# Two-layer graph network: destination one-hots, gather indices and copies of the aggregation stage made by ScalarE, and VectorE's additions into one accumulator interleaved with other work

## Chip, cores and metric

One core of a Trainium2 chip. The metric is the device time of one execution in microseconds (us); runs of the kernel before give a median of 9343.24 us (9332.7 to 9353.0, three runs). The engines are called PE (TensorE), DVE (VectorE), ACT (ScalarE), POOL (GpSimd) and SP (SyncE, which here only issues DMAs).

## The reference, cut to what matters

12,500 nodes with 128 features, 212,500 edges sorted by destination (padded here to 1664 tiles of 128 edges). The first layer takes, for each node, the mean of its in-neighbours' features and of its out-neighbours' features:

```python
def _mean_aggregate(feats, seg_ids, num_segments):
    s = jax.ops.segment_sum(feats, seg_ids, num_segments=num_segments)
    cnt = jax.ops.segment_sum(jnp.ones((feats.shape[0],), feats.dtype), seg_ids, num_segments=num_segments)
    return s / jnp.maximum(cnt, 1.0)[:, None]
agg_s2d = _mean_aggregate(x[src], dst, n)
agg_d2s = _mean_aggregate(x[dst], src, n)
out = x @ W_self + b_self + 0.5 * (agg_s2d @ W_s2d + b_s2d) + 0.5 * (agg_d2s @ W_d2s + b_d2s)
x = _layernorm(x + out)
```

The second layer is attention over the same edges (q, k, v from a layer norm of x, a softmax over the edges of each destination, a sum of messages), a feed-forward part and a last layer norm. Only the first aggregation and the q, k, v that follow from it are touched here.

## The kernel before

The program runs in stages, each ended by a barrier of all engines. A table stage sorts out indices; `stage_slots` scatters one row per edge into a table in HBM, `slot_tab`, ordered by source block; `stage_sums`, the stage of this change, makes both sums and streams the first layer's node work behind them; `stage_attention` and `stage_collect` follow. All four long stages are loops of 104 turns (`TURNS`), and in each POOL issues 16 or so indirect DMAs a turn, one per tile of 128 edges.

In `stage_sums` one turn is four quads k = 0 to 3 of four tiles each. For each quad POOL gathers the 128 source rows of each tile into `xs` (`gather`, L1190, four buffers, so a gather waits for the sums of the quad four before: `summed`, and for its indices: `idx_set`). PE multiplies them with a one-hot matrix of the destinations, `hot` (`sums_of`, L1210, two buffers), four tiles into one PSUM bank. DVE adds the upper and the lower half of the result to two windows of `in_sum` in SBUF (`add`, L1319 and L1321), whose places are numbers that DVE's sequencer loads from a table.

In the first 98 turns there is slot work beside it: 18 tiles of `slot_tab` a turn, loaded by SP in two halves of nine tiles (`load`, L1128), in six groups of three. A group's one-hot `slot_hot` is made by DVE two groups ahead (`slot_spread`, L1331, three buffers), PE makes three products (`slot_sums`, L1220, three PSUM banks), and DVE adds each to a block of `out_sum` (`slot_add`, L1340). The groups are spread over the quads as (0, 1), (2), (3, 4), (5). Two tiles can go to the same block, so each of these additions waits until the one before is written; all 18 signal one counting semaphore. The blocks' numbers are loaded three at a time, ahead of each group (`load_steps`, L524), and the quads' windows eight at a time at the start of the turn.

From turn 8 on (`FIRST_LAG`) each turn also carries one block of 128 nodes through the first layer in a pipeline over four turns: counts and their reciprocals (DVE), means (ACT, L1275), transposes and first layer (PE), bias (DVE, L1355), two layer norms (moments and rescaling on DVE, the root on ACT), q, k, v (PE, L1251), their bias (DVE, L1367) and the stores (SP).

Each engine's order is that of the calls in its `turns`, and every engine works through it in order. DVE's turn is, for each quad: `index` for the quad three ahead (L1306: gather indices converted to integers), the slot work of the quad's groups, `add`, `spread` for the quad two ahead (L1311: `hot`), and the node parts of this quad. `slot_spread` of a half's first group first copies two columns of the loaded half away, `slot_low` and `slot_edge` (L1328, L1329), which `stage_collect` needs later. ACT has only five small activations a turn. A turn's loop body is written once (`Fori` at L1048, turns 12 to 96); turns 1 to 7 are another loop (L1044), turns 8 to 11 and 97 are unrolled, and turns 98 to 103 have no slot work.

## Time and profile before

| | |
|---|---|
| median of three runs | 9343.24 us |
| the profiled execution | 9342.85 us |
| its span (first to last instruction) | 9340.9 us |
| busy: PE, DVE, ACT, POOL | 5667.7, 5638.4, 1053.0, 6628.3 us |
| granted TensorE clock, mean | 0.697 |
| first and last gather of `stage_sums` | 2315.7 and 4903.0 us |
| gathers, scatters of the other long stages | 161.8 to 2302.2, 4944.1 to 7078.0, 7101.5 to 9299.6 us |

### The profile page before, as it was taken

The numbers are of one execution on the slowest core, as the hardware profiler recorded it, in microseconds if no ns is written. First come the engines' busy times: TensorE is split into PE (matmuls) and PEld (weight loads), VectorE is DVE, ScalarE is ACT, GpSimd is POOL, SyncE is SP. The second block draws the span as 40 slices with busy tenths as digits, with TensorE's granted clock in tenths as the row PEclk, the third lists the DMA queues.
The fourth block names the chain that finished last, engine by engine and source line by source line (L and its number), as shares of the span: only waits on it lengthen the run. The fifth ranks groups of instructions, "written<-read, shape, count | busy, mean of one in ns | idle before, by whom it ended". The sixth has DMA issues, their size and how long they took to land. (4 is left out here: it accounts for less than half of the span.)

```text
span 9340.9 us, 135926 instructions
## 1 busy us (share of the span) xinstructions
PE 5667.7 (61%) x27549; PEld 4912.5 (53%) x27550; DVE 5638.4 (60%) x18812; ACT 1053.0 (11%) x3242; POOL 6628.3 (71%) x6743
## 2 busy tenths in 40 slices
PE   4877777776656655556555556555554455555555
PEld 3766766775555555555543444444443454455454
DVE  6555555555766666666655776776775455555554
ACT  0111111111000000000001111111110011111111
POOL 3777777777766666666666777777776777777776
PEclk9667666665777777777767877777875556665565
DMA  7444454454443433444335666666663222222222
GB/s 187 132 132 132 132 133 131 133 132 116 107 107 105 108 105 106 107 107 107 106 87 135 157 157 159 156 157 158 157 156 92 55 58 58 58 58 58 58 58 50
DMA packets 1179153, 1052.50 MB, mean 113 GB/s; under 512 B 293987, under 2 KB 1016119, under 8 KB 1178311
## 3 DMA queue, kind: packets, MB, share of 16 engines
q1 hardware_dynamic: 963031, 601.02, 25.3%
q0 software_dynamic: 216064, 450.86, 18.5%
q8 instruction: 17, 0.28, 0.0%
q14 instruction: 41, 0.34, 0.0%
HBM read 762.42 MB, written 288.84 MB: 113 GB/s over the span
## 5 line engine op out<-in xcount | busy, mean ns | idle before, releaser
L1190 POOL DMA_INDIRECT a_xs<-x,a_gat_idx x1664 | 1676.0, 1007 | 924.7 <-DVE a_gat_idx L1306 503.6
L2150 POOL DMA_INDIRECT d_rows<-messages,d_idx x1728 | 1672.3, 968 | 549.4 <-issue 484.2
L894 POOL DMA_INDIRECT slot_tab<-p_rows,p_slot_idx x1664 | 1634.3, 982 | 521.4 <-issue 432.4
L1806 POOL DMA_INDIRECT b_qs<-q_tab,b_gat_idx x1664 | 1627.9, 978 | 512.2 <-issue 449.9
L2171 PE MATMUL d_sum_ps<-d_rows,d_hot 128*128 128x128 f32 x3456 | 786.8, 401 | 844.2 <-DMA d_rows<-messages,d_idx 738.7
L1220 PE MATMUL a_slot_ps<-a_slots,a_slot_hot 128*128 128x132 f32 x3528 | 744.7, 366 | 805.7 <-DVE a_slot_hot L1331 776.5
L1824 PE MATMUL b_kv_ps<-b_win,b_hot_t 128*128 128x256 f32 x3328 | 1118.6, 506 | 179.8 <-DVE b_hot_t L1937 169.2
L2171 PEld LDWEIGHTS d_sum_ps<-d_rows,d_hot 128*128 128x128 f32 x3456 | 692.8, 298 | 926.9 <-issue 489.5
L1220 PEld LDWEIGHTS a_slot_ps<-a_slots,a_slot_hot 128*128 128x128 f32 x3528 | 649.9, 267 | 876.6 <-DVE a_slot_hot L1331 443.7
L2276 DVE TENSOR_TENSOR s_work<-s_work,d_sum_ps 128x128 f32 x1728 | 496.4, 287 | 1001.3 <-PE d_sum_ps L2171 770.9
L1824 PEld LDWEIGHTS b_kv_ps<-b_win,b_hot_t 128*128 128x128 f32 x3328 | 854.7, 265 | 389.2 <-DVE b_hot_t L1937 186.7
L622 PE MATMUL p_curv_ps<-p_wc,p_attr_t 128*128 128x8 f32 x3328 | 611.1, 312 | 434.7 <-DVE p_curv L628 433.5
L622 PEld LDWEIGHTS p_curv_ps<-p_wc,p_attr_t 128*128 128x128 f32 x3328 | 594.8, 268 | 509.0 <-issue 507.1
L913 PE MATMUL p_xd_ps<-a_sums,p_hot_t 128*128 x3328 | 739.4, 393 | 0.0
L1210 PE MATMUL a_sum_ps<-a_xs,a_hot 128*128 128x132 f32 x3328 | 683.7, 373 | 44.5 <-issue 40.5
L1210 PEld LDWEIGHTS a_sum_ps<-a_xs,a_hot 128*128 128x128 f32 x3328 | 653.7, 285 | 76.7 <-issue 46.0
L1944 DVE TENSOR_TENSOR b_prod<-b_kv_ps,b_qs 128x512 f32<-128x512 f32 x416 | 287.8, 692 | 624.8 <-issue 343.7
L913 PEld LDWEIGHTS p_xd_ps<-a_sums,p_hot_t 128*128 128x128 f32 x3328 | 656.8, 293 | 0.0
L1340 DVE TENSOR_TENSOR a_sums<-a_sums,a_slot_ps 128x132 f32 x1764 | 513.7, 291 | 193.7 <-DVE a_sums L1340 184.2
L988 DVE TENSOR_SCALAR p_slot_idx<-p_slot 128x4 int32<-128x4 f32 x416 | 77.8, 187 | 834.5 <-DMA slot_tab<-p_rows,p_slot_idx 834.0
L979 DVE SCALAR_TENSOR_TENSOR p_junk<-iota,e_block,p_based 128x98 f32<-128x98 f32 x1664 | 437.8, 320 | 58.4 <-DVE e_base L975 0.2
L1866 ACT ACTIVATE b_vd<-b_kv_ps 128x512 f32<-128x512 f32 x416 | 248.4, 597 | 1712.0 <-DVE b_message L1967 1485.9
(234 smaller groups left out, 8196.7 us busy)
## 6 DMA issues: line engine op xcount, KB each, us to landing
a_slots<-slot_tab SPq DMA_DIRECT2D x196, 594.0 KB
p_attr_t<-edge_attr SPq DMA_DIRECT2D x416, 256.0 KB, 2.8
messages<-b_message SPq DMA_DIRECT2D x416, 256.0 KB, 2.5
p_rel<-rel_rows SPq DMA_DIRECT2D x416, 128.0 KB
b_rel<-rel_rows SPq DMA_DIRECT2D x416, 128.0 KB, 4.0
b_win<-kv_win SPq DMA_DIRECT2D x416, 128.0 KB, 3.9
d_rows<-messages,d_idx POOLq DMA_INDIRECT x1728
slot_tab<-p_rows,p_slot_idx POOLq DMA_INDIRECT x1664
```

The source lines that it names most:

```text
L622: ins = pe.matmul(self.ps[:, u, :], self.attr_t[:, i, u, :], self.wc[:], start=True, stop=True)
L894: pool.indirect_dma_start(sh.slot_tab, bass.IndirectOffsetOnAxis(ap=slot_idx[:, k, u:u + 1], axis=0), rows[:, k, u, :], None).then_inc(sca ...
L913: ins = pe.matmul(xd_ps[k % 2][:, u, :], hot_t[:, k % 2, u * P:(u + 1) * P], x_win[:, bass.ds(half, 1), :], start=True, stop=True)
L1190: pool.indirect_dma_start(xs[:, k, u, 0:D], None, x, bass.IndirectOffsetOnAxis(ap=gat_idx[:, k, u:u + 1], axis=0)).then_inc(gathered[k], 16)
L1210: ins = pe.matmul(sum_ps[k % 2][:, 0:ROW], hot[:, k % 2, u, :], xs[:, k, u, :], start=(u == 0), stop=(u == QUAD - 1))
L1220: ins = pe.matmul(slot_ps[g % 3][:, u, :], slot_hot[:, g % 3, u, :], slots[:, g // per_half, g % per_half * TRIPLE + u, :], start=True, st ...
L1340: dve.tensor_tensor(to, to, slot_ps[g % 3][:, u, :], ALU.add)\
L1806: pool.indirect_dma_start(qs[:, k % 4, u, :], None, sh.q_tab, bass.IndirectOffsetOnAxis(ap=gat_idx[:, k % 4, u:u + 1], axis=0)).then_inc(g ...
L1824: ins = pe.matmul(kv_ps[k % 2][:, u, :], hot_t[:, k % 2, u * P:(u + 1) * P], win[:, k % 4, :], start=True, stop=True)
L2150: pool.indirect_dma_start(rows[:, k, u, :], None, sh.messages, bass.IndirectOffsetOnAxis(ap=idx[:, k, u:u + 1], axis=0)).then_inc(gathered ...
L2171: ins = pe.matmul(sum_ps[k][:, u, :], hot[:, k, u, :], rows[:, k, u, :], start=True, stop=True)
L2276: dve.tensor_tensor(to, to, sum_ps[k][:, u, :], ALU.add).then_inc(added[k * QUAD + u].sem, 1)
```

## The change

1. ACT makes the gather indices (`index`) and the destination one-hots (`spread`) in DVE's place. A one-hot is now made in two steps: four activations give |iota - rel| of 128 columns each into a new tile `dist`, and one of 512 columns gives relu(1 - dist). The values are the same, 1 or 0.
2. ACT copies `slot_low` and `slot_edge` (`keep`), after the one-hots of quads 1 and 3 and in the turn in which the half is used, where before they were copied with the half's first one-hot, two groups ahead of its products. SP's reload of a half waits for this copy as well (`slots_kept`).
3. The two biases are added by PE with a product of one row (`ones[0:1]` by the bias's row) into the same bank, and ACT copies the banks out (`first_out`, `qkv_copy`) where DVE added.
4. Each of the 18 slot additions has a semaphore of its own, and DVE alternates them with one-hots, counts and the two window additions (`add_low`, `add_high`, which now signal each other too). The blocks' numbers are loaded six, three, six and three at a time, at the start of each quad.

```diff
+        idx_set, gathered, dist_set, hot_set, summed, low_added, sum_added = (sc.sem_each(n, SLOTS) for n in (
+            "idx_set", "gathered", "dist_set", "hot_set", "summed", "low_added", "sum_added"))
+        slots_in, slots_kept = (sc.sem_each(n, 2) for n in ("slots_in", "slots_kept"))
         slot_hot_set, slot_summed = (sc.sem_each(n, GROUPS) for n in ("slot_hot_set", "slot_summed"))
-        slot_added = sc.sem_counted("slot_added", GROUP_TURN)
+        slot_added = sc.sem_each("slot_added", GROUP_TURN)
...
@@ -1125,6 +1127,7 @@
         def _(sp):
             def load(it, d, h):
                 wait(sp, slot_summed[(h + 1) * per_half - 1], it.before(d))
+                wait(sp, slots_kept[h], it.before(d))
                 sp.dma_start(slots[:, h], sh.slot_tab[slot_rows(it, d, h), :].rearrange("(u p) c -> p u c", p=P))\
                     .then_inc(slots_in[h], 16)
...
@@ -1235,8 +1238,8 @@
 
                 wait(pe, norm_t_out, it.before(d - 1))
                 for i in range(3):
-                    ins = pe.matmul(mid_ps[:, 0, :], turned[:, i, :], w_first[:, i, :], start=(i == 0), stop=(i == 2))
-                ins.then_inc(first_made, 1)
+                    pe.matmul(mid_ps[:, 0, :], turned[:, i, :], w_first[:, i, :], start=(i == 0), stop=False)
+                pe.matmul(mid_ps[:, 0, :], ones[0:1, :], b_all[0:1, :], start=False, stop=True).then_inc(first_made, 1)
 
...
@@ -1248,7 +1251,8 @@
             def qkv(it, d):
                 wait(pe, norm_t_out, it.after(d))
                 wait(pe, qkv_set, it.before(d))
-                pe.matmul(qkv_ps[:], normed_t[:], w_qkv[:], start=True, stop=True).then_inc(qkv_made, 1)
+                pe.matmul(qkv_ps[:], normed_t[:], w_qkv[:], start=True, stop=False)
+                pe.matmul(qkv_ps[:], ones[0:1, :], b_qkv[0:1], start=False, stop=True).then_inc(qkv_made, 1)
...
         @block.scalar
         def _(act):
-            act.wait_ge(made, n_made)
+            def index(it, d, k):
+                wait(act, gathered[k], it.before(d, 16 * QUAD))
+                act.activation(gat_idx[:, k, :], sh.src_cols[:, quad_tiles(it, d, k)], ACT.Copy).then_inc(idx_set[k], 1)
+
+            def spread(it, d, k):
+
+                wait(act, *freed(hot_set, k, 1, it, d))
+                for u in range(QUAD):
+                    ins = act.activation(dist[:, u, :], sh.iota[:], ACT.Abs, scale=-1.0,
+                                         bias=sh.rel_cols[:, quad_tile(it, d, k, u)])
+                ins.then_inc(dist_set[k], 1)
+                wait(act, dist_set[k], it.after(d))
+                wait(act, *freed(summed, k, 2, it, d))
+                act.activation(hot[:, k % 2], dist[:], ACT.Relu, scale=-1.0, bias=ones[:, 0:1]).then_inc(hot_set[k], 1)
+
+            def keep(it, h):
+                at = slot_tiles(it, 0, h)
+                wait(act, slots_in[h], it.after(0, 16))
+                act.activation(sh.slot_low[:, at], slots[:, h, :, D + 1], ACT.Copy)
+                act.activation(sh.slot_edge[:, at], slots[:, h, :, D + 2], ACT.Relu).then_inc(slots_kept[h], 1)
...
+            def first_out(it, d):
+                wait(act, first_made, it.after(d))
+                wait(act, y_set[0], it.before(d))
+                act.activation(first[:], mid_ps[:, 0, :], ACT.Copy).then_inc(first_set[0].sem, 1)
...
+            def qkv_copy(it, d):
+                wait(act, qkv_made, it.after(d))
+                wait(act, q_stored, it.before(d, 16))
+                wait(act, kv_stored, it.before(d, 48))
+                act.activation(qkv_out[:], qkv_ps[:], ACT.Copy).then_inc(qkv_set, 1)
...
             def turns(it, slot_work, more, bp, sums):
...
+                last = isinstance(it.q, int) and it.q == TURNS - 1
+                for k in range(SLOTS):
+                    if sums:
+                        go_ahead(it, last, k, index, 3)
+                        go_ahead(it, last, k, spread, 2)
+                    if slot_work and k % 2:
+                        keep(it, k // 2)
+                    if bp and k == 0:
+                        at_block(bp, lambda it, d: norm2.roots(act, eps, it, d), -2)
+                        at_block(bp, first_out, -1)
+                        at_block(bp, qkv_copy, -3)
+                    if bp and k == 1:
+                        at_block(bp, means)
+                    if bp and k == 2:
+                        at_block(bp, lambda it, d: norm1.roots(act, eps, it, d), -1)
+                    if bp and k == 3:
+                        at_block(bp, turned_out)
+                        at_block(bp, normed_out, -2)
+            act.wait_ge(ready, 3)
+            start_ahead(act, index, 3)
+            start_ahead(act, spread, 2)
+            act.wait_ge(made, n_made)
+            run_sum_blocks(act, turns, dict(dmas=(0, 1), several=((16 * QUAD, 0), (16 * QUAD, 1))),
+                           counts=(-3, -2, -1, 1), dmas=(-3,), several=((48, -3),))
...
-            def add(it, k, low, high):
+            dve.memset(ones[:], 1.0).then_inc(ready, 1)
+
+            def add_low(it, k, low):
                 wait(dve, summed[k], it.after())
+                wait(dve, *freed(low_added, k, 1, it))
+                to = in_sum[0:HALF, bass.ds(low, 1), :].rearrange("p o c -> p (o c)")
+                dve.tensor_tensor(to, to, sum_ps[k % 2][0:HALF, 0:ROW], ALU.add).then_inc(low_added[k], 1)
+
+            def add_high(it, k, high):
                 wait(dve, *freed(sum_added, k, 1, it))
-                to = in_sum[0:HALF, bass.ds(low, 1), :].rearrange("p o c -> p (o c)")
-                dve.tensor_tensor(to, to, sum_ps[k % 2][0:HALF, 0:ROW], ALU.add)
                 to = in_sum[HALF:P, bass.ds(high, 1), :].rearrange("p o c -> p (o c)")
                 dve.tensor_tensor(to, to, sum_ps[k % 2][HALF:P, 0:ROW], ALU.add).then_inc(sum_added[k], 1)
...
                     wait(dve, slots_in[h], it.after(d, 16))
-                    at = slot_tiles(it, d, h)
-                    dve.tensor_scalar(sh.slot_low[:, at], slots[:, h, :, D + 1], 0.0, None, ALU.add)
-                    dve.tensor_scalar(sh.slot_edge[:, at], slots[:, h, :, D + 2], 0.0, None, ALU.max)
...
-            def slot_add(it, g, blocks):
+            def slot_add(it, g, u, block):
                 wait(dve, slot_summed[g], it.after())
-                for u in range(TRIPLE):
-                    wait(dve, *freed(slot_added, g * TRIPLE + u, 1, it))
-                    to = out_sum[:, bass.ds(blocks[u], 1), :].rearrange("p o c -> p (o c)")
-                    dve.tensor_tensor(to, to, slot_ps[g % 3][:, u, :], ALU.add)\
-                        .then_inc(slot_added[g * TRIPLE + u].sem, 1)
+                wait(dve, *freed(slot_added, g * TRIPLE + u, 1, it))
+                to = out_sum[:, bass.ds(block, 1), :].rearrange("p o c -> p (o c)")
+                dve.tensor_tensor(to, to, slot_ps[g % 3][:, u, :], ALU.add).then_inc(slot_added[g * TRIPLE + u], 1)
...
-            def qkv_sum(it, d):
-                wait(dve, qkv_made, it.after(d))
-                wait(dve, q_stored, it.before(d, 16))
-                wait(dve, kv_stored, it.before(d, 48))
-                dve.tensor_tensor(qkv_out[:], qkv_ps[:], b_qkv[:], ALU.add).then_inc(qkv_set, 1)
...
+            def slots_ahead(it, g, more):
+                d, gg = (g + 2) // GROUPS, (g + 2) % GROUPS
+                if more or not d:
+                    slot_spread(it, d, gg)
+
+            def slot_blocks(it, k):
+                first = GROUPS_AT[k][0] * TRIPLE
+                n = len(GROUPS_AT[k]) * TRIPLE
+                t = it.q * GROUP_TURN + first
+                return load_steps(nc, dve, sh.slot_block, slice(t, t + n) if isinstance(it.q, int) else bass.ds(t, n),
+                                  BLOCKS - 1)
...
             def turns(it, slot_work, more, bp, sums):
-                last = isinstance(it.q, int) and it.q == TURNS - 1
                 if sums:
                     windows = load_quads(nc, dve, sh.quad_blocks, it, BLOCKS - 1)
                 for k in range(SLOTS):
-                    if sums:
-                        go_ahead(it, last, k, index, 3)
+                    two = len(GROUPS_AT[k]) == 2
+                    g = GROUPS_AT[k][0]
                     if slot_work:
-                        for g in GROUPS_AT[k]:
-                            t = it.q * GROUP_TURN + g * TRIPLE
-                            at = slice(t, t + TRIPLE) if isinstance(it.q, int) else bass.ds(t, TRIPLE)
-                            blocks = load_steps(nc, dve, sh.slot_block, at, BLOCKS - 1)
-                            d, gg = (g + 2) // GROUPS, (g + 2) % GROUPS
-                            if more or not d:
-                                slot_spread(it, d, gg)
-                            slot_add(it, g, blocks)
-                    if sums:
-                        add(it, k, *windows[2 * k:2 * k + 2])
-                        go_ahead(it, last, k, spread, 2)
+                        blocks = slot_blocks(it, k)
+                        slots_ahead(it, g, more)
+                        slot_add(it, g, 0, blocks[0])
+                        if two:
+                            slots_ahead(it, g + 1, more)
+                            slot_add(it, g, 1, blocks[1])
                     if bp and k == 0:
                         wait(dve, sum_added[SLOTS - 1], it.before() if sums else TURNS)
-                        wait(dve, slot_added[-1], it.before() if slot_work else SLOT_TILES)
+                        wait(dve, slot_added[-1], it.before() if slot_work else SLOT_TURNS)
                         at_block(bp, counts_of)
+                    if slot_work and two:
+                        slot_add(it, g, 2, blocks[2])
+                        slot_add(it, g + 1, 0, blocks[3])
+                    if sums:
+                        add_low(it, k, windows[2 * k])
+                    if slot_work:
+                        if two:
+                            slot_add(it, g + 1, 1, blocks[4])
+                        else:
+                            slot_add(it, g, 1, blocks[1])
+                    if sums:
+                        add_high(it, k, windows[2 * k + 1])
+                    if slot_work:
+                        if two:
+                            slot_add(it, g + 1, 2, blocks[5])
+                        else:
+                            slot_add(it, g, 2, blocks[2])
                     if bp and k == 1:
-                        at_block(bp, first_sum, -1)
+                        at_block(bp, lambda it, d: norm1.moments(dve, it, d), -1)
                         at_block(bp, lambda it, d: norm2.rescale(dve, it, d), -2)
-                        at_block(bp, qkv_sum, -3)
                     if bp and k == 3:
                         at_block(bp, y_of, -1)
-            start_ahead(dve, index, 3)
-            start_ahead(dve, spread, 2)
...
-            run_sum_blocks(dve, turns, dict(dmas=(0, 1, 2), several=((16 * QUAD, 0), (16 * QUAD, 1), (16 * QUAD, 2))),
-                           counts=(-3, -2, -1, 1), dmas=(-3, -1), several=((48, -3),))
+            run_sum_blocks(dve, turns, dict(dmas=(0, 1, 2)), counts=(-3, -2, -1, 1), dmas=(-1,))
...
```

DVE, the loop body of turns 12 to 96, end of quad 0's slot work before the change (`a_slot_ps1` is group 1's bank, `a_sum_ps0` the quad's sums, ISA a register operation of the sequencer):

```order
L524 TENSOR_LOAD slot_block
L141 REGISTER_ALU
L1328 ISA
L1328 TENSOR_SCALAR slot_low<-a_slots 128x9
L1329 REGISTER_ALU
L1329 TENSOR_SCALAR slot_edge<-a_slots 128x9
L1331 TENSOR_TENSOR a_slot_hot<-iota,a_slots 128x384
L1340 ISA
L1340 TENSOR_TENSOR a_sums<-a_sums,a_slot_ps1 128x132
L141 REGISTER_ALU
L1340 ISA
L1340 TENSOR_TENSOR a_sums<-a_sums,a_slot_ps1 128x132
```

The same place after the change, from the reciprocal of the counts to the next quad's load:

```order
L1389 RECIPROCAL a_inv<-a_count 128x2
L1380 ISA
L1380 TENSOR_TENSOR a_sums<-a_sums,a_slot_ps0 128x132
L1380 ISA
L1380 TENSOR_TENSOR a_sums<-a_sums,a_slot_ps1 128x132
L1360 ISA
L1360 TENSOR_TENSOR a_sums<-a_sums,a_sum_ps0 64x132
L1380 ISA
L1380 TENSOR_TENSOR a_sums<-a_sums,a_slot_ps1 128x132
L1365 ISA
L1365 TENSOR_TENSOR a_sums<-a_sums,a_sum_ps0 64x132
L1380 ISA
```

The register operation per addition (L141) is gone, the copies and the load have left the middle of the quad, and a window addition stands between two slot additions.

DVE, the start of the loop body after the change:

```order
L1048 UNCONDITIONAL_BRANCH
L1048 ISA
L524 TENSOR_LOAD quad_blocks
L524 ISA
L524 TENSOR_LOAD slot_block
L1372 TENSOR_TENSOR a_slot_hot<-iota,a_slots 128x384
```

Before, the conversion of a gather index stood between the two loads; now nothing does, and the second one loads six numbers in place of three.

## Rows read from the trace of the kernel before

**Rows 1.** Windows: PE, PEld, DVE, ACT, POOL busy us (instructions), clock, DMA share, GB/s.
```profile
2619.50:4770.80 2151.30, 1278.20 (x6720) 1169.18 (x6720) 1408.17 (x4788) 162.65 (x504) 1366.15 (x1346) 0.74 0.40 106
2384.60:2504.90 120.30, 76.12 (x410) 69.68 (x410) 83.74 (x264) 0.00 (x0) 91.05 (x97) 0.76 0.44 113
2504.90:2594.20 89.30, 59.65 (x322) 54.28 (x320) 64.04 (x217) 7.82 (x20) 67.16 (x69) 0.71 0.44 114
160.00:2303.00 2143.00, 1660.06 (x9970) 1493.06 (x9969) 1223.70 (x5814) 288.58 (x831) 1634.09 (x1664) 0.66 0.49 131
```
**Rows 2.** DVE's sequencer by line: ns min/median/max, first and last start in us.
```profile
L1048 DVEq ALU_OP  x85: 45/45/45, 2619.5 to 4770.8; - x85
L524 DVEq TENSOR_LOAD <-slot_block x1020: 721/732/964, 2348.0 to 9308.2; - x170
L524 DVEq TENSOR_LOAD <-quad_blocks x104: 1823/1832/1929, 2346.1 to 4890.9; - x104
```
**Rows 3.** Waits, 2400 to 4780 us: total us, times, longest.
```profile
PE a_slot_ps L1220 <- DVE a_slot_hot L1331: 758.8, 288, 4.4
POOL a_xs L1190 <- DVE a_gat_idx L1306: 468.3, 347, 2.1
DVE a_sums L1340 <- DVE a_sums L1340: 177.2, 1136, 0.2
```
**Rows 4.** Timeline of DVE in one turn: start, duration, idle before it and what ended it.
```profile
4209.99 0.17 DVE L1306 TENSOR_SCALAR a_gat_idx<-src_cols 128x4 int32 x1 [2.40 <-issue]
4210.88 0.56 DVE L1331 TENSOR_TENSOR a_slot_hot<-iota,a_slots 128x384 f32<-128x384 f32 x1 [0.72 <-issue]
...
4213.46 0.17 DVE L1328 TENSOR_SCALAR slot_low<-a_slots 128x9 f32 x1 [0.80 <-issue]
...
4213.66 0.55 DVE L1331 TENSOR_TENSOR a_slot_hot<-iota,a_slots 128x384 f32<-128x384 f32 x1
...
4220.88 0.29 DVE L1355 TENSOR_TENSOR a_first<-a_mid_ps,a_b_all 128x128 f32<-128x128 f32 x1
...
4222.33 0.55 DVE L1367 TENSOR_TENSOR a_qkv_out<-a_qkv_ps,a_b_qkv 128x384 f32<-128x384 f32 x1
4222.79 0.16 DVE L1306 TENSOR_SCALAR a_gat_idx<-src_cols 128x4 int32 x1
4223.35 0.56 DVE L1331 TENSOR_TENSOR a_slot_hot<-iota,a_slots 128x384 f32<-128x384 f32 x1 [0.39 <-issue]
...
4228.20 0.69 DVE L1311 TENSOR_TENSOR a_hot<-iota,rel_cols 128x512 f32<-128x512 f32 x1
4228.81 0.16 DVE L1306 TENSOR_SCALAR a_gat_idx<-src_cols 128x4 int32 x1
4228.90 0.56 DVE L1331 TENSOR_TENSOR a_slot_hot<-iota,a_slots 128x384 f32<-128x384 f32 x1
```
**Rows 5.** POOL by line, 2384 to 2505 us: busy us, mean ns, idle before.
```profile
L1190 POOL DMA_INDIRECT a_xs<-x,a_gat_idx x97 | 92.1, 949 | 29.6 <-issue 25.9 <-DVE a_gat_idx L1306 3.7
```
**Rows 6.** ACT by line and form, whole span.
```profile
L1866 ACT ACTIVATE b_vd<-b_kv_ps 128x512 f32<-128x512 f32 x416 | 248.4, 597 | 1712.0 <-DVE b_message L1967 1485.9 <-PE b_kv_ps L1824 226.1
L944 ACT ACTIVATE p_rows<-e_tail 128x8 f32 x408 | 85.6, 210 | 1807.3 <-DMA slot_tab<-p_rows,p_slot_idx 1807.3
L1275 ACT ACTIVATE a_terms<-a_sums,a_inv 128x128 f32 x90 | 36.1, 401 | 791.6 <-DVE a_inv L1350 791.6
```
**Rows 7.** PE by line and form, 2619.5 to 4770.8 us.
```profile
L1238 PE MATMUL a_mid_ps<-a_w_first,a_turned 128*128 128x128 f32 x504 | 69.9, 275 | 0.0
L1251 PE MATMUL a_qkv_ps<-a_w_qkv,a_normed_t 128*128 128x384 f32 x168 | 68.1, 487 | 0.0
```
**Rows 8.** Timeline of SP, one reload of a half, and windows of 0.5 us behind it (columns of rows 1).
```profile
4213.38 0.38 SPq L1128 DMA_DIRECT2D a_slots<-slot_tab  x1
4216.50:4217.00 0.50, 0.00 (x0) 0.00 (x0) 0.41 (x5) 0.00 (x0) 0.00 (x0) 0.50 1.09 347
4217.50:4218.00 0.50, 0.00 (x0) 0.00 (x0) 0.18 (x1) 0.27 (x1) 0.07 (x1) 0.50 0.00 0
```

30 lines of the change are left out of this document (4 added, 26 removed).

## The prediction

> **What bounds the kernel now.** I read the windows of the stages first. In turns 12 to 96 of the aggregation stage no engine is busy all the time: of 2151.3 us DVE is busy 1408, POOL 1366 and PE 1278 [rows 1]. DVE's loop counter is stepped 85 times between 2619.5 and 4770.8 us [rows 2], so a turn takes 2151.3 / 84 = 25.61 us. In turns 2 to 7, where no node block runs along, six turns fill 120.3 us [rows 1], 20.05 each.
>
> Second, who waits. POOL waits 468 us for DVE's gather indices and PE 759 us for DVE's slot one-hots, while the only wait of DVE that another recorded instruction ends is for its own previous addition, 177 us [rows 3]. Third, DVE's timeline: its other gaps are put down to "issue", and they stand where its sequencer loads numbers [rows 4]: a load of three takes 0.73 us, one of eight 1.83 us [rows 2]. So DVE, sequencer and datapath together, fills the 25.61 us, though it is busy for 16.8. POOL is the next bound: in the early turns a gather takes 949 ns and 0.305 us pass before each [rows 5], 16 x 1.254 = 20.05 us a turn.
>
> **The change on DVE, per turn of 25.61 us.** I take the distance from one start to the next, since neighbours overlap.
> - Destination one-hots gone: 4228.20 to 4228.81 is 0.61 us [rows 4], four times: 2.44.
> - Gather indices gone: the first stands in the open with 0.17, the others take about 0.1 (4228.81 to 4228.90) [rows 4]: 0.5.
> - `slot_low`, `slot_edge`: 4213.46 to 4213.66, 0.20, twice: 0.40 [rows 4].
> - First layer's bias 0.29 and q, k, v's bias 0.46 (4222.33 to 4222.79) [rows 4]: 0.75.
> - Waits of an addition for the one before: 177.2 us in 1136 times, 0.156 each [rows 3], 12 a turn. In the new order three pairs of slot additions are still neighbours (one in quad 0, two in quad 2), so nine go: 1.4. The semaphore of its own for each takes no time away by itself; it removes register operations of the sequencer, which I count as nothing, since additions follow each other by the wait and not by them.
> - Loads of numbers. Before, the open gaps are 2.40 and 0.72 at the turn's start, 0.80, 0.72, 0.39 and 0.80 later, and none where a one-hot of 0.69 us ran ahead (4228.90) [rows 4]: 5.83. A load of six isn't in the trace. Its bounds are the loads of three and of eight, 0.73 and 1.83 [rows 2]; in proportion it is 1.39, which I take. At the start the two loads now stand together: 2.40 - 1.83 = 0.57 for the loop, 1.83 and 1.39 make 3.79. The loads of three of quads 1 and 3 leave 0.80 each, that of six in quad 2 1.1 behind a short instruction. Sum 6.49: 0.66 more than before. With the bounds for the two loads of six it is 0.7 less or 1.5 more.
>
> 25.61 - 2.44 - 0.5 - 0.40 - 0.75 - 1.4 + 0.66 = **20.8 us**, between 19.4 and 21.7 by the bounds.
>
> **What is added elsewhere.** ACT is busy 162.65 / 84 = 1.9 us a turn [rows 1]. It gets 4 index copies and 4 column copies at no more than 0.21 (the 128x8 copy), 16 activations of 128 columns at 0.40 (`a_terms`, also with an operand per partition), 4 one-hots and 2 bank copies at about 0.60 (the 512-column copy) [rows 6]: 1.7 + 6.4 + 3.6, in all 13.6 us. That lies beside 20.8 us. What is queued behind each wait of ACT: the relu of quad k+2 waits for the products of quad k, and behind it stand the node parts and the next index. The index of quad k+3 is needed only when POOL has issued the three quads between, some 15 us, so ACT does not hold POOL. If this cover were gone, the 16 activations alone would be 6.4 us a turn.
>
> PE gets two products of one row. Their nearest rows are the full ones of the same width, two passes each: 2 x 0.275 and 2 x 0.487 [rows 7], 1.5 us, more than nothing. PE is busy 1278.2 / 84 = 15.2 us of 25.6, so 16.7 of 20.8 after. POOL loses its waits for indices and falls to its own pace, 20.05; the slower DVE decides. SP's reload of a slot half is late next: it now waits for ACT's copies, which stand behind the relu that waits for quad 1's products (quad 3's for the second half).
>
> I add 0.2 us for small waits where PE is at the lower clock and DVE follows it: a turn of **21.0 us**.
>
> **Sum.** 85 loop turns and turn 97 gain 4.61 each, 396.5 us. Turns 8 to 11 take 89.3 / 4 = 22.3 us [rows 1] and come to about 21.0: 5.2. Turns 0 to 7 are at POOL's pace already and turns 98 to 103 have no slot work: nothing. 9342.85 - 401.7 = 8941 us. The profiled execution is 0.4 us from the median, so the forecast of the median is **8940**. A tenth of a microsecond per turn is 8.6 us of it.
>
> **Rivals.**
> 1. *POOL is the bound.* If the load of six is cheaper or hides, DVE falls below 20.05 to 20.2 and POOL's pace shows: 86 x 5.4 + 8 = 472, 8871 us. For it: both estimates are within 4%, and POOL did run at this pace in turns 2 to 7 [rows 1, 5]. Against: it needs half of the new loads to vanish.
> 2. *PE is the bound at a lower clock.* The granted clock is 0.74 in the loop, that is 48% of the time at 2.4 GHz and the rest at 1.2 GHz [rows 1]. At 2.4 GHz alone PE would need 16.7 x 0.74 = 12.4 us a turn, at 1.2 GHz alone 24.7. It equals 21.0 at a mean of 0.59, and at 0.55 the turn is 22.5 us: 86 x 3.1 = 267, 9076 us. For it: PE's slack shrinks, and in the scatter stage, where PE is busy 1660 of 2143 us, the clock is only 0.66 [rows 1]. Against: that stage still turns in 20.6 us (2143 / 104). The Trainium skill, "TensorE: Matmul & The Clock Gate", Part 1, says that the throttled clock is the default and that activity releases it. By that rule a PE with fewer gaps is granted more, this rival falls away and the time is that of the forecast or of rival 1; here the busier scatter stage has 0.66 and the loop with its gaps 0.74 [rows 1], which does not bear it out.
> 3. *Slower: the reload of the slot half closes a loop.* Before, a reload is issued at 4213.38 and its traffic is through between 4217.0 and 4217.5, 3.9 us later [rows 8], and DVE takes the half up only two quads on, without a wait [rows 3]. After the change the copies of the half end some 1.3 us after quad 1's products (0.6 and two times 0.2, and a wait), and the data is there at 5.3 us. DVE begins with quad 1's windows 1.0 to 2.6 us after those products (PE at the lower clock or not, my estimate from the order) and comes to the half's one-hot 4.4 us later, so it wants it at 5.4 to 7 us. The slack is 0 to 1.6 us. The turn is 25.6 again, and beyond that the kernel slower, from a landing of about 9 to 10 us on; at 11 us the turn would be 26.3 to 27.9, in the middle 1.5 more than now, 86 x 1.5 = 129, 9472 us. Against: nothing else on SP's queue grows, and the traffic in the loop is 106 GB/s against 347 at the reload's peak [rows 1, 8].
> 4. *No change: ACT's one-hots lie on the path.* On DVE a quad's one-hot takes 0.61 us, on ACT 4 x 0.31 to 0.40 and 0.60, about 2.0 [rows 4, 6]. If each quad waits for it, 4 x (2.0 - 0.61) = 5.5 us a turn come back, a little more than the 4.6 that are gained: with what overlaps about 25.6 again, 9340. The Trainium skill, "ScalarE: Activation LUTs", Rules for kernel authors, says to use VectorE and not ScalarE for relu, max, add; by that rule alone this is the outcome. Against: the one-hots are made two quads ahead, some 10 us before PE needs them.
>
> **Chances.** The forecast (DVE's path, a turn of 20.4 to 21.8) 0.58; rival 1 0.17; rival 2 0.18; rival 3 0.03; rival 4 0.03; the rest is unknown. Faster or slower by 0.2% (19 us) is about what a measurement can tell from no change. Faster takes the first three cases and some of the rest, 0.95; same 0.02, slower 0.03. The range goes from rival 1 with a little room, 8862, to the middle of rival 2, 9090; the forecast's own range is 8890 to 9010.
>
> **What would show it.** The step of DVE's loop counter should fall from 25.61 to about 21.0 us. Right for the loads: one of six at 1.39 us, 3.8 us of idle DVE at the turn's start. Right for the additions: waits of one for another fall from 12 to 3 a turn. POOL should wait for indices no more, or only a little. ACT should be busy 12 to 14 us a turn, PE 16 to 17 at a clock near 0.74. Rival 1 shows as DVE waiting for products whose rows came late, rival 2 as DVE waiting for PE at 0.50, rival 3 as DVE or PE waiting for the load of `a_slots`, rival 4 as PE waiting for `a_hot` from ACT. The prediction is wrong if a turn is outside 20.0 to 22.7 us, or if another stage's time moves by more than a few microseconds.

## The result and the profile after

The kernel with the change takes **8899.11 us** (median of 4 runs, 8895.11 to 8909.33), the kernel before 9342.47 in the same job: a ratio of **0.953** (95% interval 0.951 to 0.954). The forecast was 8940 with a range of 8862 to 9090. The profiled execution took 8895.11 us, its span is 8893.5.

First the windows from POOL's first gather of the stage to the loop, of the loop, and from the stage's last gather to the next stage's first. Columns as in [rows 1].

```profile
core 0: us, PE busy (x) PEld busy (x) DVE busy (x) ACT busy (x) POOL busy (x), PEclk, DMA share, GB/s
2316.70:2603.70 287.00, 164.51 (x965) 147.81 (x966) 162.37 (x472) 124.47 (x409) 207.37 (x214) 0.79 0.44 114
2603.70:4310.00 1706.30, 1224.18 (x7054) 1010.57 (x7052) 1006.58 (x3613) 872.39 (x3023) 1296.76 (x1344) 0.88 0.50 134
4443.20:4492.20 49.00, 28.52 (x66) 14.64 (x65) 9.54 (x44) 7.54 (x25) 1.23 (x3) 0.53 0.27 53
```

Second, DVE's sequencer: a loop turn takes (4310.0 - 2603.7) / 84 = **20.31 us**, where it was 25.61 [rows 2].

```profile
L1048 DVEq ALU_OP  x85: 45/45/45, 2603.7 to 4310.0; - x85
...
L524 DVEq TENSOR_LOAD <-slot_block x824: 723/948/1982, 2347.3 to 8861.3; - x165
```

The loads from `slot_block` are of three and of six numbers now; one of six lasts

```profile
L524 DVEq TENSOR_LOAD <-slot_block x1: 1383/1383/1383, 3621.3 to 3621.3; - x1
```

1.38 us; at the turn's start it stands behind the one of eight, 1.83. Third, the waits within the loop, and POOL's group of gathers there.

```profile
engine line waited for: us in total, times, longest us
...
DVE a_slot_hot L1372 <- issue: 524.0, 337, 3.9
POOL a_xs L1193 <- issue: 382.8, 1256, 0.3
...
DVE a_sums L1380 <- DVE a_sums L1380: 55.0, 247, 0.2
...
POOL a_xs L1193 <- ACT a_gat_idx L1276: 26.8, 88, 0.3
...
DVE a_sums L1360 <- PE a_sum_ps L1213: 20.9, 43, 1.6
...
DVE a_slot_hot L1372 <- DMA a_slots<-slot_tab: 9.8, 20, 1.1
```

```profile
line engine op names shapes xcount | busy us, mean ns | idle before us <-releasers
L1193 POOL DMA_INDIRECT a_xs<-x,a_gat_idx x1344 | 1297.0, 965 | 409.6 <-issue 382.8 <-ACT a_gat_idx L1276 26.8
```

POOL never stands for more than 0.3 us: 1297.0 busy and 409.6 between the gathers fill the 1706.3 us, and 16 x (0.965 + 0.305) = 20.32 us is the turn. POOL's wait for indices in the loop has fallen from 454.3 us to 26.8. DVE's wait for its own last addition is down from 1008 times in the loop, twelve a turn, to 247, three a turn. So POOL is the bound, which was rival 1; that DVE stands close behind is seen in its timeline (start, duration, and in brackets the idle time and its releaser).

```profile
start us, us, engine line op out<-in xcount [idle before <-releaser]
3602.87 0.56 DVE L1372 TENSOR_TENSOR a_slot_hot<-iota,a_slots 128x384 f32<-128x384 f32 x1 [3.78 <-issue]
3603.34 0.28 DVE L1380 TENSOR_TENSOR a_sums<-a_sums,a_slot_ps 128x132 f32 x1
...
3605.22 0.29 DVE L1380 TENSOR_TENSOR a_sums<-a_sums,a_slot_ps 128x132 f32 x1 [0.22 <-DVE a_sums L1380]
3605.44 0.28 DVE L1360 TENSOR_TENSOR a_sums<-a_sums,a_sum_ps 64x132 f32 x1
3605.73 0.29 DVE L1380 TENSOR_TENSOR a_sums<-a_sums,a_slot_ps 128x132 f32 x1
3606.05 0.29 DVE L1365 TENSOR_TENSOR a_sums<-a_sums,a_sum_ps 64x132 f32 x1
3606.38 0.29 DVE L1380 TENSOR_TENSOR a_sums<-a_sums,a_slot_ps 128x132 f32 x1
3607.15 0.56 DVE L1372 TENSOR_TENSOR a_slot_hot<-iota,a_slots 128x384 f32<-128x384 f32 x1 [0.47 <-issue]
...
3611.52 0.56 DVE L1372 TENSOR_TENSOR a_slot_hot<-iota,a_slots 128x384 f32<-128x384 f32 x1 [1.40 <-issue]
...
3615.62 0.56 DVE L1372 TENSOR_TENSOR a_slot_hot<-iota,a_slots 128x384 f32<-128x384 f32 x1 [0.47 <-issue]
...
3622.72 0.56 DVE L1372 TENSOR_TENSOR a_slot_hot<-iota,a_slots 128x384 f32<-128x384 f32 x1 [3.71 <-issue]
```

From 3602.87 to 3622.72 DVE takes 19.85 us with no wait for another engine. Its sequencer's stretches before quads 0 to 3 are 3.78, 0.47, 1.40 and 0.47 us, 6.12 in all. Over 83 turns in the timeline the shortest is 19.66, the median 20.29, the longest 21.6.

The balance of the profiled executions, 447.4 us of span: 445.0 in the loop (2151.3 to 1706.3), 16.8 from the first gather to the loop (303.8 to 287.0). Given back are 7.9 between the stage's last gather and the next stage's first (41.1 to 49.0), 1.0 from the loop's last turn to the last gather, and 5.5 in other stages and ahead of the first gather. Of these 5.5 the last stage has 6.1: from its first gather to the end of the span it takes 2245.5 us where it took 2239.4, with the same code, while the attention stage is 1.6 shorter. That lies within what this last stage does without any change to it: over the kernels below it takes 2237 to 2250 us, and 2270 once (e2).

These windows are cut by DVE's counter. By POOL's own gathers the same 460.8 us from the stage's first gather to its last lie as follows: turns 0 to 7 gain 2.8 us, turns 8 to 11 gain 1.1, the 86 turns 12 to 97 gain 452.8 (2150.5 to 1707.1 and 50.2 to 40.8), turns 98 to 103 gain 4.1.

### The profile page after: what moved, and what is told of

Read it like the earlier page. It is cut to its first block and busy times, and to the rows that moved or that the text cites. A ratio compares the mean times of both kernels' runs of the same rounds, so it can differ in the third digit from the quotient of the medians.

```text
span 8893.5 us, 140317 instructions
## 1 busy us (share of the span) xinstructions
PE 5630.9 (63%) x27941; PEld 4749.7 (53%) x27942; DVE 5149.7 (58%) x17393; ACT 1932.5 (22%) x6326; POOL 6563.7 (74%) x6743
## 5 line engine op out<-in xcount | busy, mean ns | idle before, releaser
L1193 POOL DMA_INDIRECT a_xs<-x,a_gat_idx x1664 | 1605.9, 965 | 534.3 <-issue 473.6
L2217 PE MATMUL d_sum_ps<-d_rows,d_hot 128*128 128x128 f32 x3456 | 813.3, 411 | 831.5 <-DMA d_rows<-messages,d_idx 730.1
L2217 PEld LDWEIGHTS d_sum_ps<-d_rows,d_hot 128*128 128x128 f32 x3456 | 715.2, 306 | 918.6 <-DVE s_work L2322 470.8
L1223 PE MATMUL a_slot_ps<-a_slots,a_slot_hot 128*128 128x132 f32 x3528 | 600.0, 318 | 294.8 <-DVE a_slot_hot L1372 274.0
L1213 PE MATMUL a_sum_ps<-a_xs,a_hot 128*128 128x132 f32 x3328 | 604.9, 339 | 211.1 <-issue 186.6
L1223 PEld LDWEIGHTS a_slot_ps<-a_slots,a_slot_hot 128*128 128x128 f32 x3528 | 525.8, 223 | 347.0 <-DVE a_slot_hot L1372 325.5
L1213 PEld LDWEIGHTS a_sum_ps<-a_xs,a_hot 128*128 128x128 f32 x3328 | 538.7, 243 | 299.4 <-issue 255.1
L1372 DVE TENSOR_TENSOR a_slot_hot<-iota,a_slots 128x384 f32<-128x384 f32 x588 | 328.3, 558 | 633.2 <-issue 598.1
```

The source lines that it names most:

```text
L1193: pool.indirect_dma_start(xs[:, k, u, 0:D], None, x, bass.IndirectOffsetOnAxis(ap=gat_idx[:, k, u:u + 1], axis=0)).then_inc(gathered[k], 16)
L1213: ins = pe.matmul(sum_ps[k % 2][:, 0:ROW], hot[:, k % 2, u, :], xs[:, k, u, :], start=(u == 0), stop=(u == QUAD - 1))
L1223: ins = pe.matmul(slot_ps[g % 3][:, u, :], slot_hot[:, g % 3, u, :], slots[:, g // per_half, g % per_half * TRIPLE + u, :], start=True, st ...
L2217: ins = pe.matmul(sum_ps[k][:, u, :], hot[:, k, u, :], rows[:, k, u, :], start=True, stop=True)
```

## Experiments

Every turn below is a loop turn, (last minus first start of DVE's loop counter) / 84, in us; "DVE busy" is its busy time per turn. "Gather" is the mean one in the loop, in us; where POOL does not wait, the gap between two stays 0.305 us. Turn, DVE busy, gather and clock come from one profiled execution of each kernel. The ratio is to the kernel before in the same job.

```
                     turn  DVE busy  gather  clock  median    ratio, 95% interval
before              25.61   16.8     1.016   0.74   9342.5
changed             20.31   12.0     0.965   0.88   8899.1   0.9527 (0.9510 to 0.9543)
e1_offload_only     22.19   12.8     0.959   0.78   9057.4   0.9682 (0.9668 to 0.9697)
e2_order_only       22.66   15.9     0.983   0.79   9118.2   0.9744 (0.9729 to 0.9759)
e3_counted          20.47   11.9     0.974   0.85   8909.8   0.9527 (0.9514 to 0.9540)
e4_bias_on_dve      20.54   12.8     0.978   0.87   8906.7   0.9524 (0.9511 to 0.9537)
e5_extra_load       20.29   12.0     0.963   0.87   8902.9   0.9526 (0.9512 to 0.9541)
e6_12_gathers       20.18   12.0     0.975   0.87   8834.5   0.9451 (0.9437 to 0.9466)
e7_hot_on_dve       21.22   14.3     0.991   0.85   8974.4   0.9607 (0.9593 to 0.9622)
e8_opening          20.54   12.8     0.978   0.86   8887.1   0.9509 (0.9496 to 0.9522)
e9_scalar_hot       20.58   12.7     0.949   0.85   8924.0   0.9532 (0.9518 to 0.9547)
e10_used_load       23.86   12.1     0.953   0.72   9209.2   0.9837 (0.9822 to 0.9852)
e11_open_keep_tail  20.46   12.0     0.974   0.87   8909.7   0.9515 (0.9502 to 0.9528)
e12_load_keep       21.81   12.0     0.972   0.80   9032.5   0.9661 (0.9645 to 0.9677)
```

### The two halves of the change

**e1_offload_only**: DVE's additions as before.

```diff
-        slot_added = sc.sem_each("slot_added", GROUP_TURN)
+        slot_added = sc.sem_counted("slot_added", GROUP_TURN)
...
+                        for g in GROUPS_AT[k]:
...
+                            slots_ahead(it, g, more)
+                            for u in range(TRIPLE):
+                                slot_add(it, g, u, blocks[u])
...
```

> ACT makes the destination one-hots, the indices, the copies and copies out the biased banks as in the changed kernel, while DVE's additions stand as before: three slot additions in a row on one counting semaphore, the two halves of a quad's sum in a row, numbers loaded by threes. Theory (DVE's path is a sum of its instructions, sequencer stretches and waits, and ACT's help takes 2.44 + 0.5 + 0.40 + 0.75 = 4.1 us of it): a turn of 21.5 us, POOL with some 1.2 us of waits a turn, 8985 us. Rival A (ACT's help alone suffices, the order of the additions gives nothing because POOL's pace of 20.3 us is reached anyway): turn 20.3, 8900 us. Rival B (the gain lies in the order and the semaphores): above 23 us a turn, over 9110 us.

Measured: 22.19 us. Two waits of the loop:

```profile
DVE a_slot_hot L1372 <- issue: 545.1, 504, 3.2
...
DVE a_sums L1380 <- DVE a_sums L1380: 155.6, 1007, 0.2
```

The theory's 21.5 missed by 0.7. The four terms hold in their sum, 4.09 us, but the stretches of the sequencer in the open are 545.1 / 84 = 6.49 us, where they were 5.83 [rows 4]: the destination one-hots had hidden 0.66 us of loads. 25.61 - 4.09 + 0.66 = 22.18. Rivals A and B both fall. The terms were not tried one by one here.

**e2_order_only**: one-hots, indices, copies and biases back on DVE.

```diff
-                    .then_inc(slot_added[g * TRIPLE + u].sem, 1)
+                    .then_inc(slot_added[g * TRIPLE + u], 1)
...
+                    if slot_work and two:
+                        slot_add(it, g, 2, blocks[2])
+                        slot_add(it, g + 1, 0, blocks[3])
+                    if sums:
+                        add_low(it, k, windows[2 * k])
...
```

> The kernel before with the new order of DVE's additions alone (a semaphore for each slot addition, slot additions alternating with the halves of the sums, loads of six, three, six, three numbers); one-hots, indices, copies and biases stay on DVE. By the terms of the prediction (9 waits fewer at 0.156, loads 0.66 more): a turn of 24.9 us, 9280 us. By what the changed kernel's trace leaves for this part (25.61 - 4.1 - 19.85 of DVE's free pace = 1.7 us): 23.9 us a turn, 9197 us. Rival (order gives nothing): 25.6 us, 9343 us.

Measured: 22.66 us, 2.95 less than before, more than either sum had it.

```profile
DVE a_slot_hot L1334 <- issue: 212.4, 237, 1.4
DVE a_gat_idx L1306 <- issue: 199.4, 84, 2.4
...
DVE a_sums L1342 <- DVE a_sums L1342: 54.5, 245, 0.2
```

The loads leave (212.4 + 199.4) / 84 = 4.90 us in the open, 0.93 less than before and not 0.66 more: with one-hots on DVE the four loads of six, three, six and three leave less in the open than the six of three. The other 2.02 us are the additions. The 2.02 is what remains when the loads are taken off. Nine waits of 0.156 are 1.4 of it; the rest is in the steps. DVE's timelines show it: in the old order (here that of e1)

```profile
3617.36 0.56 DVE L1372 TENSOR_TENSOR a_slot_hot<-iota,a_slots 128x384 f32<-128x384 f32 x1 [3.09 <-issue]
3617.95 0.29 DVE L1380 TENSOR_TENSOR a_sums<-a_sums,a_slot_ps 128x132 f32 x1
3618.39 0.29 DVE L1380 TENSOR_TENSOR a_sums<-a_sums,a_slot_ps 128x132 f32 x1 [0.15 <-DVE a_sums L1380]
```

a slot addition starts 0.59 us behind its one-hot and 0.45 behind the one before it; in the changed kernel's turn above it is 0.47 behind every one-hot, and 0.21 to 0.33 behind an instruction that is neither a one-hot nor a slot addition.

Both halves alone give 3.42 and 2.95 us, together 6.37, but the whole change 5.30. Of the 1.07 us between, 0.68 are loads: alone the halves change the open stretches by +0.66 and -0.93, together by 524.0 / 84 - 5.83 = +0.41. The rest is left to POOL, which stops the turn at its pace.

**e3_counted**: one counting semaphore for the slot additions again, order kept.

```diff
-        slot_added = sc.sem_each("slot_added", GROUP_TURN)
+        slot_added = sc.sem_counted("slot_added", GROUP_TURN)
...
-                dve.tensor_tensor(to, to, slot_ps[g % 3][:, u, :], ALU.add).then_inc(slot_added[g * TRIPLE + u], 1)
+                dve.tensor_tensor(to, to, slot_ps[g % 3][:, u, :], ALU.add).then_inc(slot_added[g * TRIPLE + u].sem, 1)
...
```

> The changed kernel with one counting semaphore for the slot additions again, order kept. Prediction's step (register operations of the sequencer count as nothing, DVE's path stays at 19.85 us and POOL's 20.3 decides): turn 20.3 us, 8899 us. Rival (they are on the path and make up the 0.95 us by which DVE came out shorter than worked out: a gap of 0.12 us in front of each addition that follows a one-hot, and the same at others): DVE's path 20.8 us, above POOL's, turn 20.8, 8940 us.

Measured: 20.47 us, which is 16 x (0.974 + 0.305), POOL's pace in that run. The ratio is that of the change, so with this order a semaphore for each addition gains nothing. But POOL's pace would hide a difference on DVE, and DVE's rows do show one: it waits 86.9 us (144 times) for the quads' products in this loop, against 20.9 us (43 times) in the changed kernel. Its own path is the shorter one here: a slot addition starts 0.45 us behind a neighbouring slot addition, where the changed kernel has 0.51 (three times a turn), and 0.24 us behind a quad's lower window addition, where it has 0.30 (four times), and the sequencer's open stretches are 507.1 us, where it has 524.0. By these numbers the own semaphores lengthen DVE's path by some 0.6 us a turn, my estimate.

### What decides the turn

**e4_bias_on_dve**: the two biases added on DVE, no one-row products, no bank copies on ACT.

```diff
-                pe.matmul(qkv_ps[:], normed_t[:], w_qkv[:], start=True, stop=False)
-                pe.matmul(qkv_ps[:], ones[0:1, :], b_qkv[0:1], start=False, stop=True).then_inc(qkv_made, 1)
+                pe.matmul(qkv_ps[:], normed_t[:], w_qkv[:], start=True, stop=True).then_inc(qkv_made, 1)
...
+                        at_block(bp, qkv_sum, -3)
...
```

> The changed kernel with the two bias additions on DVE as before, and without PE's products of one row and ACT's copies out of those banks. Theory (DVE's path 19.85 + 0.75 = 20.6 us, 0.3 above POOL's pace; the epilogue after the last gather gets its 8 us back): 85 x 0.3 - 8, 8915 us, turn 20.6, stretch from the last gather of the loop's stage to the first of the next 41 us. Rival A (POOL's pace still covers it): turn 20.3 and 8891 us. Rival B (PE is what bounds, and 1.5 us of products fewer a turn shorten it): turn below 20.2, under 8885 us.

Measured: 20.54 us, again 16 x (0.978 + 0.305). The stretch between the gathers of the two stages is 40.8 us (4471.3 to 4512.1), as expected. DVE is busy 0.8 us more a turn, but its sequencer's open stretches fall from 524.0 / 84 = 6.24 us to 479.2 / 84 = 5.70, so its path is only 0.3 us longer, and the turn 0.22. POOL again never waits for more than 0.3 us; it is the gathers that are longer, 0.978 us against 0.965. So in these two executions moving the biases to PE gives 19 us in the loop (1725.1 to 1706.3) and costs 8 behind it; the ratios, 0.9524 and 0.9527, show no difference.

**e5_extra_load**: a load of eight numbers at the end of DVE's turn.

```diff
+                    if slot_work and not isinstance(it.q, int) and k == 3:
+                        load_quads(nc, dve, sh.quad_blocks, it, BLOCKS - 1)
```

> The changed kernel with one more load of eight numbers, whose values nobody uses, at the end of each of DVE's loop turns. It takes 1.83 us of DVE's sequencer and touches no other engine. Theory (DVE's free pace is 19.85 us, POOL's 20.3 to 20.5 decides): DVE's path becomes 21.7 us and is the bound, the turn grows by only 1.2 to 1.4 us, +110 us, 9010 us. Rival A (DVE is the bound already): the whole 1.83 us shows, turn 22.2, 9055 us. Rival B (DVE has more than 1.8 us of room): turn 20.4, 8900 us.

The run tells nothing of this: its trace has 104 loads from `quad_blocks`, as many as the changed kernel, since a load whose values nobody uses doesn't stay in the program. It is a second run of the change (20.29 us, the same ratio).

**e6_12_gathers** leaves out the rows of every fourth tile.

```diff
-                for u in range(QUAD):
+                for u in range(QUAD - 1):
                     pool.indirect_dma_start(xs[:, k, u, 0:D], None, x, bass.IndirectOffsetOnAxis(
...
```

> The changed kernel with three gathers a quad instead of four, so that POOL issues 12 a turn and its pace falls from 20.3 to 15.3 us; the rows of every fourth tile are left out of the incoming sums (zeros stand in their place), all other work on PE, DVE and ACT stays. Theory (POOL is the bound in the loop, DVE is next): the loop turn comes to DVE's free pace, 19.85 us (19.7 to 20.0), 0.5 less; the turns without node block or slot work gain more, about 3 us in each of the first 8 and some 4 in each of the last 6; the epilogue is as it was: 8899 - 40 - 24 - 24 = 8811 us. Rival A (not POOL but PE or ACT's one-hots set the 20.3): turn 20.3 still. Rival B (DVE's order only looks like 19.85 because it is pulled along): turn well under 19.5.

Measured: 20.18 us, though POOL alone would need 15.4.

```profile
POOL a_xs L1193 <- ACT a_gat_idx L1276: 466.8, 244, 7.4
...
DVE a_slot_hot L1373 <- DMA a_slots<-slot_tab: 21.7, 35, 2.0
```

POOL now waits 466.8 us for indices, so it is no longer the bound, and the turn gains 0.13 us, not 0.5. DVE stands where it stood: its turn without POOL is 20.18 us on the mean, where the theory had 19.85. Its fastest turn is 19.57 us, most lie between 19.7 and 20.2, and 35 times it waits for the reload of a slot half, 21.7 us in all; ten turns with such a wait take 20.8 to 22.1. The 19.85 us of one turn was DVE's free pace, not its mean. **POOL's pace and DVE's own turn lie 0.1 us apart**; whoever shortens one alone gets next to nothing.

**e7_hot_on_dve**: ACT's `spread` removed, DVE's of before put back.

```diff
+                dve.tensor_tensor(hot[:, k % 2], sh.iota[:, None, :].to_broadcast([P, QUAD, P]),
+                                  sh.rel_cols[:, quad_tiles(it, d, k), None].to_broadcast([P, QUAD, P]),
+                                  ALU.is_equal).then_inc(hot_set[k], 1)
...
```

> The changed kernel with the destination one-hots back on DVE; indices, column copies and bank copies stay on ACT. Prediction's step (a one-hot costs DVE 0.61 us, four times): DVE's path 19.85 + 2.44 = 22.3 us, 9060 us. Theory after the first four runs (a one-hot in front of a number load hides part of it: the offload alone left 0.67 us of loads in the open that one-hots had covered): 22.3 - 0.7 = 21.6 us a turn, 9005 us. Rival (other work of ACT's, or POOL's pace, matters and the one-hots do not): turn 20.4, 8900 us.

Measured: 21.22 us. DVE is busy 2.3 us more a turn and its sequencer's open stretches are 433.6 / 84 = 5.16 us, 1.1 less. The one-hots are worth 0.9 us a turn in the changed kernel, not the 2.44 of their own length: loads hide behind them, and POOL takes what is left.

**e10_used_load**: the load again, its values used.

```diff
+                    if k == 3 and slot_work and not isinstance(it.q, int):
+                        windows = load_quads(nc, dve, sh.quad_blocks, it, BLOCKS - 1)
```

> The changed kernel with one more load of eight numbers at the head of quad 3 in DVE's loop turn, and this time the addition behind it uses the values, so it stays in the program: 1.83 us more of DVE's sequencer, nothing on another engine. Theory (POOL's 20.3 us decides, and DVE's own turn with the waits for the reload is 20.2 us, as the run with 12 gathers showed): turn 22.0 us, 9045 us. Older theory (DVE's free pace is 19.85 us, half a microsecond under POOL's): turn 21.7, 9015 us. Rival (DVE has room for it beside POOL): turn 20.3, 8899 us.

Measured: 23.86 us, 3.55 more for a load of 1.83. The theory had 22.0. Window and waits:

```profile
2615.30:4619.50 2004.20, 1487.10 (x7053) 1189.43 (x7052) 1014.63 (x3613) 873.00 (x3024) 1286.50 (x1350) 0.72 0.43 114
```

```profile
DVE a_slot_hot L1372 <- issue: 678.7, 336, 3.8
...
DVE a_slot_hot L1372 <- DMA a_slots<-slot_tab: 119.0, 83, 1.9
...
DVE a_sums L1360 <- PE a_sum_ps L1213: 45.0, 82, 0.7
```

Of DVE's turn, 119.0 / 84 = 1.42 us is now a wait for the reload, and 45.0 / 84 = 0.54 one for products. The open stretches are 8.08 us, 1.84 more. The clock is 0.72 where it was 0.88. By these waits it is the prediction's rival 3 (products, ACT's copies, SP's reload, DVE's one-hot); the next run tests it.

**e12_load_keep**: the same with ACT's column copies ahead of the one-hot.

```diff
+                    if slot_work and k % 2:
+                        keep(it, k // 2)
                     if sums:
                         go_ahead(it, last, k, index, 3)
                         go_ahead(it, last, k, spread, 2)
-                    if slot_work and k % 2:
-                        keep(it, k // 2)
...
```

> The run with the used extra load took 23.9 us a turn, not 22.0: DVE waited 1.42 us a turn for the reload of the slot halves and 0.54 for products, at a granted clock of 0.72. This kernel is the same, but ACT copies a half's two columns ahead of the one-hot that waits for the quad's products, so that SP's reload no longer hangs on those products. Theory (the closed loop of products, ACT's copies, reload and DVE's one-hot, prediction's rival 3, made the 1.42 us): the waits for the reload go, the turn is 22.4 us, or 22.0 if PE's clock rises with it, 9085 to 9050 us on a chip with 9345 before. Rival A (the reload is late because the traffic or PE's slot products are, not because of ACT's copies): 23.9 us, 9205 us. Rival B (the time moves into waits for products at the lower clock): 23.0 to 23.9 us.

Measured: 21.81 us, and no row of DVE waiting for the reload is left.

```profile
DVE a_slot_hot L1372 <- issue: 669.3, 336, 3.8
...
DVE a_sums L1360 <- PE a_sum_ps L1213: 7.4, 12, 0.7
```

So ACT's copies behind the products had closed the loop. 19.85 + 1.83 = 21.7 is what the free pace says. The clock came back from 0.72 to 0.80 with the shorter turn. One change to ACT's order took away the wait, part of the products' wait, and some of PE's slow clock; the three were not separated further.

### Why a gather's length differs between the kernels

Half of all gathers last 944 ns, but the mean of the loop goes from 0.949 to 1.016 us with the kernel. I set POOL's timeline beside DVE's, for five of the kernels. "One" is a slot one-hot or a destination one-hot on DVE, which read two operands from SBUF (in e9 one operand and a number per partition); the additions read one operand from PSUM.

```
                gathers of the loop that touch one        that touch none
                number  mean   over 1.005  longest     number  mean   longest
before            828   1.056     348       1.38         518   0.947   1.01
changed           471   1.003     110       1.33         873   0.942   1.01
e2_order_only     827   1.006     175       1.46         520   0.941   0.96
e7_hot_on_dve     828   1.019     245       1.46         523   0.943   0.98
e9_scalar_hot     538   0.955      48       1.07         813   0.947   1.01
```

A gather of over 1.005 us beside a one-hot ends 0.81 us (median of the 110 in the changed kernel) after that one-hot has ended, wherever that began: it stands until DVE is through. The moment decides: in the changed kernel's loop all 111 gathers that start 0.05 to 0.40 us after a one-hot last over 0.965 us, and none of the 119 that start up to 0.2 us ahead of one does. The Trainium skill, "SBUF — State Buffer", Who interferes with whom, says that a VectorE instruction with two SBUF inputs contends with a GpSimd one that reads SBUF, and that with at most one it doesn't, outside the 2-port modes, which `tensor_scalar` can enter. The rows agree for two inputs. The same section infers that a `tensor_tensor` does not hold up the descriptor generation of GpSimd's DMAs; these gathers are such DMAs and are held up by it, and the measurement decides.

**e9_scalar_hot** replaces the second SBUF operand by a number per partition. It changes a second thing with it: each one-hot becomes three instructions of a third of the length.

```diff
-                dve.tensor_tensor(slot_hot[:, g % 3], sh.iota[:, None, :].to_broadcast([P, TRIPLE, P]),
-                                  slots[:, h, u:u + TRIPLE, D + 1:D + 2].to_broadcast([P, TRIPLE, P]),
-                                  ALU.is_equal).then_inc(slot_hot_set[g], 1)
+                for i in range(TRIPLE):
+                    ins = dve.tensor_scalar(slot_hot[:, g % 3, i], sh.iota[:], slots[:, h, u + i, D + 1:D + 2], None,
+                                            ALU.is_equal)
+                ins.then_inc(slot_hot_set[g], 1)
```

> The changed kernel with each slot one-hot made by three instructions of 128 columns that compare the lane numbers with one number per partition, so that only one full operand is read from SBUF, where one instruction of 384 columns compared two. Theory (a gather on POOL is held up while DVE runs an instruction with two SBUF operands: in the changed kernel no gather outside such a one-hot lasts over 1.0 us, and 23% of those that touch one do): the mean gather of the loop falls from 0.965 to 0.94 us, though the same number of them touches a one-hot. DVE's part gets longer, by some 0.3 us a group or 1.8 a turn: turn 22.0, 9040 us. Rival (long gathers come from elsewhere and only happen beside one-hots, or from any DVE instruction that reads SBUF): the mean stays at 0.96 or rises.

Measured: the longest of 1664 gathers (min/median/max in ns), first in the changed kernel, then in this one:

```profile
L1193 POOL DMA_INDIRECT a_xs<-x,a_gat_idx x1664: 940/944/1335, 2316.7 to 4443.2; - x185
```

```profile
L1193 POOL DMA_INDIRECT a_xs<-x,a_gat_idx x1664: 941/947/1068, 2330.5 to 4468.1; - x185
```

The median is 3 ns higher in this job, whose kernel before took 9364 us; the mean of the loop fell to 0.949 all the same, and no gather lasts over 1.07 us. So it is DVE's one-hot that makes the long gathers, and its form that sets how long they are. That it is the second SBUF operand is not shown. Of the 49 gathers of the loop that still last over 1.005 us, 48 end 0.81 to 0.82 us after one of the new one-hots has ended, as the long ones did before. One of them (first DVE, then POOL):

```profile
4110.09 0.67 DVE L1373 TENSOR_SCALAR a_slot_hot<-iota,a_slots 128x128 f32<-128x128 f32 x3
```

```profile
4110.50 1.07 POOL L1193 DMA_INDIRECT a_xs<-x,a_gat_idx  x1 [0.30 <-issue]
```

4110.50 + 1.07 is 0.81 us behind 4110.09 + 0.67. And in the kernel before, the rescaling of the second norm reads one tensor from SBUF, with numbers per partition, and a gather that starts 0.15 to 0.20 us after it is stretched too:

```profile
3822.33 0.35 DVE L205 TENSOR_SCALAR a_y_out<-a_first,a_norm_mean_var,a_norm_rstd 128x128 f32<-128x128 f32 x1
```

```profile
3822.50 0.99 POOL L1190 DMA_INDIRECT a_xs<-x,a_gat_idx  x1 [0.30 <-issue]
```

There are 71 such pairs in that loop; the gathers last 0.987 us on the mean, 1.007 at most, and end 0.81 to 0.83 us after the rescaling. Beside the additions, which read PSUM, none is stretched: of the 250 gathers of that loop that have one running 0.15 us after their start the longest lasts 0.95 us. So one tensor from SBUF is enough to hold a gather up, and e9's one-hots may hold it up for less because they read one operand or because they are shorter. Three instructions of 128 columns that still read two operands would tell these apart; no run has them. DVE's part grew by 0.14 us a group and not 0.3 (three instructions of 128 columns start 0.61 us ahead of the next one, the single one 0.47), so the turn is 20.58 us, DVE's: it waits for others for only 2.7 us in the whole loop. Nothing is won.

### Versions meant to be faster

**e8_opening** goes on from e4.

```diff
-            dve.memset(out_sum, 0.0).then_inc(zeroed, 1)
...
-            start_ahead(act, index, 3)
+            start_ahead(act, index, 4)
             start_ahead(act, spread, 2)
+            act.activation(out_sum, ones[:, 0:1, None].to_broadcast([P, BLOCKS, ROW]), ACT.Copy, scale=0.0)\
+                .then_inc(zeroed, 1)
...
```

> A version meant to beat the changed kernel where POOL's pace leaves it something: biases on DVE as before (the epilogue's 8 us come back), ACT clears the outgoing sums beside DVE's clearing of the incoming ones, and the fourth quad's gather indices are made before the wait for the weights. In the changed kernel POOL stands 15.0 us before its 13th gather. Theory (POOL is the bound from its first gather on, so every microsecond that it stands in the opening counts): 13 to 15 us less at the opening and 8 in the epilogue, turn 20.4 as before, 8877 us. Rival (the opening's time comes back as waits in turns 0 to 7, where DVE or PE then is what bounds): 8891 us.

Measured: 8887.1 us, in one job with 8902.9 for e5 (the change over again), and their times don't overlap (8881.6 to 8888.3; 8895.1 to 8904.7).

```profile
2318.20:2591.70 273.50, 166.07 (x944) 150.99 (x945) 154.39 (x477) 133.48 (x402) 205.80 (x213) 0.79 0.46 119
4450.00:4490.40 40.40, 13.61 (x47) 8.53 (x48) 13.28 (x55) 5.43 (x17) 1.26 (x3) 0.63 0.34 71
```

The opening is 13.5 us shorter than the 287.0 and the stretch behind the loop 8.6 shorter than the 49.0, as meant. But the loop took it back: 84 turns of 20.54 against e5's 20.29, 21 us, with gathers of 0.978 against 0.963 us. From the first gather of this stage to the first of the next the two profiled executions take the same, 2172.2 and 2172.7 us. The 13 us by which they differ lie in the later stages, whose code is the same. So the lower median is measured, but not shown to come from these edits; against its own base e4 (2185.9 us for the same stretch) the opening is worth 13.7 us.

**e11_open_keep_tail**: the opening of e8, e12's order of ACT's copies, and the biases on DVE only in turns without gathers.

```diff
+                if bias:
+                    ins = pe.matmul(qkv_ps[:], ones[0:1, :], b_qkv[0:1], start=False, stop=True)
...
-                        at_block(bp, qkv_copy, -3)
+                        if sums:
+                            at_block(bp, first_out, -1)
+                            at_block(bp, qkv_copy, -3)
...
```

> A version meant to beat the changed kernel: the opening as in the run before (ACT clears the outgoing sums, the fourth quad's indices ahead of the wait), biases by PE in the loop but by DVE in the six turns after the last gather, and ACT copies the columns of a slot half ahead of its one-hot, so that the reload starts earlier. Theory: loop turn 20.3 (POOL's pace) with almost no waits of DVE for the reload, 13 to 15 us less at the opening, 8 in the epilogue: 8876 us, some 10 less than with the biases on DVE throughout. Rival (the earlier copies hold up the one-hots, or the reload's waits were nothing): turn not below 20.3 and 8890 us.

Measured: 8909.7 us at a ratio of 0.9515, not told apart from e8's 0.9509 or the change's 0.9527. The opening is 277.0 us and the stretch behind 40.3, as meant; the waits for the reload are gone, and the turn is POOL's 20.46 all the same.

## Why the prediction was right, and where its steps were off

The direction and the range held, and so did the cause of the gain, work and waits taken off DVE's path. What bounds the turn afterwards was wrong, and the gain forecast was 41 us short. The turn, 20.31 us, lies outside the forecast's own 20.4 to 21.8; that the time lies inside its 8890 to 9010 is luck: what turns 8 to 97 gained, 453.9 us, gives 9342.85 - 453.9 = 8889 us by itself, and in the parts for which nothing was foreseen another 6.5 us were lost on balance.

- **DVE's path, 20.8 us.** Mis-sized: 19.85 in a free turn and 20.18 on the mean where POOL does not bound it (e6). The four parts that ACT took over were right in their sum (4.09, by e1 to 0.01). The additions gave 2.02 and not 1.4, for I priced only the recorded waits and not the closer starts. The loads cost 0.3 more than before (6.12 to 5.83) and not 0.66: quads 1 and 3 leave 0.47 in the open and not 0.80, quad 2 leaves 1.40 and not 1.1. The load of six at 1.39 (1.38) and the turn's start at 3.79 (3.78) came out.
- **Own semaphores count as nothing**: right for the turn (e3), only because POOL bounds it; on DVE's path they cost some 0.6 us.
- **"The slower DVE decides."** This failed, and rival 1 came in its place, at 20.31 and not 20.05 to 20.2. Its condition was half of the new loads vanishing; of the 0.95 us by which DVE's free turn is shorter the loads gave 0.37 and the additions 0.6. I had POOL's pace from turns 2 to 7 [rows 5]. In the loop before, the gathers averaged 1366 / 1346 = 1.015 us [rows 1], a pace of 21.1; it fell to 20.3 with the change. About half of the fall belongs to the destination one-hots, for with them back on DVE the mean is 0.991 (e7); the rest was not taken apart.
- **Turns 8 to 11, 5.2 us**: by POOL's gathers 1.1 (2497.03 to 2579.64 before, 2495.27 to 2576.74 after); turns 0 to 7, where nothing was foreseen, gained 2.8. DVE's counter shows 16.8 for all of these turns, since DVE no longer trails POOL by as much: at the loop's end POOL has 107 gathers left where it had 102.
- **The 86 turns, 396.5 us**: 452.8, of them 9.4 in turns 96 and 97 (4730.12 to 4780.33 before, 4283.85 to 4324.62 after). Turns 98 to 103, where nothing was foreseen, gained 4.1.
- **Other stages, nothing foreseen**: the last one took 6.1 us longer, more than the few microseconds that the prediction allows; its code is the same.
- **Epilogue, nothing foreseen**: +7.9 us. In the turns without gathers the node parts bound, and a one-row product costs as much as a full one; there PE is at its lower clock (0.50 from 4460 to 4480 us), and each of the two takes 0.8 us a pass. Without the one-row products the stretch is 40.8 us again (e4).

```profile
4473.70 1.65 PE L1254 MATMUL a_qkv_ps<-a_w_qkv,a_normed_t 128*128 128x384 f32 x2 [0.52 <-ACT a_normed_t L1316]
4475.28 1.64 PE L1255 MATMUL a_qkv_ps<-a_b_qkv,a_ones 1*128 1x384 f32 x2
```

- **PE's two products, 1.5 us**: 1.39, by the rows of the loop. PE as a whole is busy 14.6 us a turn, not 16 to 17, since most of its instructions ran at the higher clock.

```profile
L1254 PE MATMUL a_qkv_ps<-a_w_qkv,a_normed_t 128*128 128x384 f32 x168 | 76.7, 538 | 0.0
L1255 PE MATMUL a_qkv_ps<-a_b_qkv,a_ones 1*128 1x384 f32 x168 | 76.3, 533 | 0.0
...
L1242 PE MATMUL a_mid_ps<-a_b_all,a_ones 1*128 1x128 f32 x166 | 40.2, 321 | 0.0
```

- **ACT, at most 13.6 us**: 872.4 / 84 = 10.4. The distances start 0.31 us apart, though each lasts 389 ns.

```profile
L1282 ACT ACTIVATE a_dist<-iota,rel_cols 128x128 f32<-128x128 f32 x1343 | 424.8, 389 | 0.0
L1287 ACT ACTIVATE a_hot<-a_dist,a_ones 128x512 f32<-128x512 f32 x336 | 242.5, 722 | 834.3 <-PE a_sum_ps L1213 792.9 <-issue 38.6 <-ACT a_dist L1282 2.6
```

- **Rival 2** had the sign wrong: the clock rose from 0.74 to 0.88. PE's gaps shrank from 10.4 us a turn to 5.7. Over the changed kernels of the table the clock is the higher the shorter the turn, roughly, from 0.72 at 23.9 us to 0.88 at 20.3, but the kernel before has 0.74 at 25.6, and e10 has 0.72 though PE's gaps are only 6.2 us a turn. The Trainium skill, "TensorE: Matmul & The Clock Gate", Part 1, has activity release the throttled clock: the rise from before to changed agrees, e10 and the unchanged scatter stage, still at 0.66, do not bear it out. What sets the clock stays open.
- **Rival 3** is real and lay closer than its chance of 0.03 says: 20 waits and 9.8 us in the changed kernel, 1.42 us a turn as soon as DVE got 1.83 us longer.
- **Rival 4**: no wait of PE for `a_hot` from ACT is in the loop. Making the one-hots on ACT was right here, against the rule that the prediction cites: it is worth 0.9 us a turn (e7).

## What to carry over

When an engine's path is a chain of short instructions, price what stands between them as well: its sequencer's loads, what hides them, and the distance of starts. Work out the next bound's pace in the stretch itself and ask whether the change moves it too, since two engines 0.1 us apart make every single further step look worthless. A path that is not the bound can still close a loop: a load of 1.8 us cost 3.6, and moving ACT's copies ahead of one wait gave 2.0 of it back. When an experiment swaps an operand and shortens the instruction at once, look at what is left of the effect before naming the operand.

## What was unexpected of the hardware

- A gather that is held up by a DVE one-hot ends 0.81 us after that one-hot, and lasts up to 1.46 us instead of 0.94. A rescaling that reads one tensor from SBUF does the same on a smaller scale (0.987 us on the mean of 71 gathers).
- A product of one row takes 533 ns against 538 for a full one of 384 columns, and 321 against 285 at 128 columns (means of the changed kernel's loop).
- A semaphore for each addition, in place of one that counts, makes neighbouring additions start 0.05 to 0.07 us farther apart (e3).
